# A root of a constant ahead of ScalarE's wait for the group norm

## The diff under test

ScalarE takes the root of the constant column eps16 into a new tile, root, which nothing reads. It does so in the step of each group that squares the centred values, ahead of that step's wait.

```diff
         def per_group(name, *shape):
             return [sb(f"{name}{g}", *shape) for g in range(NG)]
 
+        root = per_group("root", 1)
...
                 copy(flat(xv[g]), R[g][0], on(g, "ctx_x"))
                 yield
+
+                A(root[g][:], eps16[:], ACT.Sqrt)
                 act.wait_ge(*at(g, "gn_p", 1))
                 A(flat(gq[g]), R[g][0], ACT.Square).then_inc(on(g, "gsq"), 1)
                 yield
```

## What the kernel has to compute

```python
_, outs = jax.lax.scan(step, s0, seq)
y = outs.transpose(1, 0, 2, 3)
gm = jnp.mean(y, axis=-1, keepdims=True)
gv = jnp.mean((y - gm) ** 2, axis=-1, keepdims=True)
y = ((y - gm) * jax.lax.rsqrt(gv + EPS)).reshape(B, L, C) * gn_w + gn_b
x = x + y * g @ Wo.T
```

## The kernel as it stood

| what | before |
|---|---|
| time, median of 3 (lowest, highest) | 352.64 us (349.84, 357.07) |
| profiled execution's own time | 351.08 us |
| its span, slowest core (all 8) | 349.3 us (344.3 to 349.3) |
| chain that ended last | PE 66%, DVE 16%, ACT 7%, issue 6% |
| busy share of the span | PE 87%, DVE 63%, ACT 51%, POOL 35% |
| table loads on ScalarE | 9 of 1283 ns: L977 2, L1007 2, L1023 2, L1051 1, L883 1, L1033 1 |
| the root of 128x128 elements, L977 | 367 ns |
| the smallest activation, 128x2, L1051 | 204 ns |

### Profiler output for the unedited kernel

One profiled execution on the slowest core, in us unless ns is written; L12 is line 12 of the kernel. 1 busy time (PEld: TensorE's weight loads), 2 busy tenths in 40 slices (PEclk: granted clock), 3 DMA queues, 4 the chain that ended last, 5 costly groups with the idle time before them and its releaser, 6 DMA issues.

```text
span 349.3 us, 6455 instructions; the slowest of 8 cores (344.3 to 349.3 us)
## 1 busy us (share of the span) xinstructions
PE 304.7 (87%) x2430; PEld 223.1 (64%) x2430; DVE 218.4 (63%) x489; ACT 179.6 (51%) x488; POOL 123.0 (35%) x128
## 2 busy tenths in 40 slices
PE   2698999999799999999986999976798679797893
PEld 2575676676447777755554678835576557586781
DVE  1456655643756368989765559998758975484103
ACT  2059788877567566636932344426134444363342
POOL 6035644554353734242430430051027711450200
PEclk9999999999999999999998999996999989999998
DMA  8998920000000000000000000000000000000001
GB/s 174 280 286 221 339 65 3 1 2 0 2 0 2 2 2 0 2 0 3 0 3 0 0 2 0 2 2 0 3 0 2 3 0 2 2 0 2 0 0 63
DMA packets 6511, 12.82 MB, mean 37 GB/s; under 512 B 3408, under 2 KB 5584, under 8 KB 5968
## 3 DMA queue, kind: packets, MB, share of 16 engines
q1 hardware_dynamic: 6192, 11.96, 12.2%
q10 hardware_dynamic: 288, 0.44, 0.5%
HBM read 11.87 MB, written 0.52 MB: 35 GB/s over the span
## 4 chain that ended last, share of the span: by engine, by line
PE 66%; DVE 16%; ACT 7%; issue 6%; DMA 2%; SPq 1%; POOL 1%; DVEq 0%; ACTq 0%; POOLq 0%
PE psum L476 10%; PE psum L499 9%; PE psum L517 8%; PE psum L534 6%; PE psum L540 5%; PE psum L788 4%; PE psum L795 3%; PE psum L642 3%; ACT p L883 3%; DVE av L1350 2%; PE psum L470 2%; PE psum L482 2%; DMA fold_w<-in_wts_dram 2%; PE psum L757 2%; PE psum L528 1%
## 5 line engine op out<-in xcount | busy, mean ns | idle before, releaser
L1086 POOL TENSOR_TENSOR p<-p,rs 128x512 f32<-128x512 f32 x64 | 66.5, 1059 | 89.3 <-DVE rs L1250 89.3
L883 ACT ACTIVATE p<-psum,nm 128x256 f32<-128x256 f32 x128 | 59.2, 478 | 21.2 <-DVE nm L1242 16.3
L1242 DVE TENSOR_REDUCE nm<-psum 128x2 f32<-128x512 f32 x64 | 41.7, 679 | 27.8 <-PE psum L476 27.5
L499 PE MATMUL psum<-wts,p 128*128 128x128 f32 x256 | 39.0, 285 | 2.1 <-ACT pt L840 2.1
L499 PEld LDWEIGHTS psum<-wts,p 128*128 128x128 f32 x256 | 28.7, 144 | 16.9 <-issue 12.5
L476 PE MATMUL psum<-c_n,q 64*128 64x256 f32 x128 | 38.1, 424 | 1.2 <-ACT q L865 0.9
L476 PE MATMUL psum<-c_w,q 64*128 64x256 f32 x128 | 37.9, 423 | 0.6 <-ACT p L883 0.5
L840 ACT ACTIVATE pt<-psum 128x512 f32<-128x512 f32 x48 | 28.1, 602 | 19.3 <-PE psum L499 19.2
L517 PE MATMUL psum<-pt,v 128*64 128x256 f32 x256 | 31.6, 386 | 0.0
L476 PEld LDWEIGHTS psum<-c_n,q 64*128 64x128 f32 x128 | 23.2, 199 | 6.3 <-ACT q L865 2.2
L883 ACT ACTIVATION_READ_ACCUMULATOR p<-psum,nm 128x1 f32 x128 | 26.8, 210 | 0.0
(11 more groups left out here) (202 smaller groups left out, 604.9 us busy)
## 6 DMA issues: line engine op xcount, KB each, us to landing
wts<-in_wts_dram SPq DMA_DIRECT2D x1, 3072.0 KB, 19.0
wts<-in_wts_dram SPq DMA_DIRECT2D x1, 2240.0 KB, 16.4
wts<-in_wts_dram SPq DMA_DIRECT2D x1, 1664.0 KB, 8.6
wts<-in_wts_dram SPq DMA_DIRECT2D x1, 1536.0 KB, 10.4
x_n<-in_x_dram SPq DMA_DIRECT2D x4, 128.0 KB, 5.2
c_n<-in_ctx_dram SPq DMA_DIRECT2D x4, 128.0 KB, 4.7
c_w<-in_ctx_dram SPq DMA_DIRECT2D x4, 128.0 KB, 4.9
out_dram<-xh SPq DMA_DIRECT2D x2, 256.0 KB, 2.2
```

Of the source, the lines that this page charges most:

```text
L499: last = tr(turn_bank(i)[:, kt * C + qt * P:kt * C + (qt + 1) * P], p0[:, i % 4, qt, kt * P:(kt + 1) * P], ident)
L883: last = A(p0[:, i % 4, qt, :], use_banks(u)[e][:, qt * C:(qt + 1) * C], ACT.Exp, bias=nm0[:, i % 8, qt:qt + 1], accum_out=rs0[:, i % 8, q ...
L1086: GT(p, p, rs0[:, i % 8].unsqueeze(2).to_broadcast([P, 2, C]), ALU.mult).then_inc(l0_div, 1)
L1242: V.tensor_reduce(nm0[:, i % 8, :], two(use_banks(u)[e]), AX, ALU.max, negate=True).then_inc(l0_max, 1)
```

## Timing with the edit

Slower: a run takes 1.2% more time than it did.

| | before | after |
|---|---|---|
| median of 9 (lowest, highest) | 350.92 us (349.84, 358.26) | 357.92 us (353.46, 398.34) |
| profiled execution's own time | 351.08 us | 354.49 us |
| its span, slowest core (all 8) | 349.3 us (344.3 to 349.3) | 352.7 us (346.3 to 352.7) |
| chain that ended last | PE 66%, DVE 16%, ACT 7%, issue 6% | PE 65%, DVE 16%, ACT 8%, issue 6% |
| table loads on ScalarE | 9 | 9 |

The ratio of after to before is 1.0115, with a 95% interval of 1.0086 to 1.0145: the kernel became slower, by 3.0 to 5.1 us with 4.0 in the middle.

What follows compares the result with a forecast made beforehand. TensorE, running its queue in order, was taken to bound the kernel at group 0. At most +1.5 us there, less later slack and 0 to 0.3 in group 1, gave about +1.1 on 352.6: 353.7 us, range 350.8 to 356.6.

Steps and rivals of the forecast that it cites:

- nothing hides the load in group 0: Group 0, before the Square: ScalarE is busy with a copy until 169.70, so load (1.28 us) and root (about 0.20) delay the Square.
- the Square and the mean product behind it come about 1.5 us later: Group 0: Square ends at 171.81 instead of 170.19, mean product starts near 172.1, TensorE runs dry for about 1.5 us.
- the real root comes only 0.9 us later: Group 0, behind the Square: the root's load is gone there (1.28 us saved, partly under the product); what follows loses 0.9 to 1.5 us.
- in group 1 the load is hidden and the end gains 0 to 0.3 us: Group 1: 5.17 us of ScalarE idle hides the load; root about 0.7 us sooner, reciprocal waits for VectorE's subtraction until 237.84.
- the number of loads stays: ScalarE's table loads: the count is unchanged, since the exponentials want their table back afterwards as before.
- the Square needs no table of its own: Both groups' Square: against the slow rival of two more loads per group, up to 360 us; slower by over 2% had chance 0.03.
- the sum: Whole kernel: +1.5 us at most in group 0, less later slack, less 0 to 0.3 in group 1: about +1.1 us.
- later slack: After group 0: takes part of its loss; the quick rival had it take all and group 1's gain stay, 352.0 us, no separate chance.

## Review

### Why the prediction was right, and what it mis-sized

The forecast was 353.7 us, 1.1 us above before, in a range of 350.8 to 356.6, and within 2%. The direction held and the change stayed within 2%. The cost itself was about three times the forecast: 3.0 to 5.1 us by the ratio. Where no core's mean granted clock was under 0.97, the kernel after took 353.5 to 354.5 us. That the forecast time lies there is luck: it was put on top of a median of 352.6 us from three executions, where before has 350.9 over nine and 350.2 over seven others, and this start, about 2 us too high, made up for a cost that was about as much too low.

- That nothing hides the load in group 0, and that the Square and the mean product behind it come about 1.5 us later: right for the Square, 1.3 us for the mean product. ScalarE finished a copy just as the centring product was done, so load (1.28 us) and root (0.20) stood in front of the Square. The mean product came 3.4 us after the start of the centring product in place of 2.1, and TensorE stood still 1.20 us, not 1.5; the reciprocal's product came 1.5 us later. The Trainium skill, "ScalarE: Activation LUTs", section "What ACT_TABLE_LOAD costs", gives 1283 ns for a load, which the trace agrees with, and a further 1380 ns of drain for each switch of table, which the trace does not show: the copy ends at 171.34 and the load starts at 171.35, the load ends at 172.63 and the root starts at 172.65.
- That the real root comes only 0.9 us later, so that what follows loses 0.9 to 1.5: the root came about 0.75 us later (3.88 us after the centring product's start in place of 3.13), but VectorE, whose queue is in order, had been held by the Square as well and took the reciprocal 1.5 us later. The lower end of that span was never in reach.
- That in group 1 the load is hidden and the end gains 0 to 0.3 us: right, with 0. With the root in group 1 alone the kernel took 350.9 and 351.0 us, as before, since VectorE's own subtraction holds the reciprocal.
- That the number of loads stays, and the Square needs no table of its own: right. There are nine before and after, and none in front of the Square once the root's table was in.
- The step that failed is the sum: at most 1.5 us in group 0, of which later slack takes a part, so about 1.1. Slack took nothing. TensorE's clock falls from 2.4 to 1.2 GHz two or three times between the norm and the last layer in each core, and cores with the same pattern of falls needed about 1.5 us more from group 0's centring product to the end (176.2 us against 174.8, 178.7 against 177.2). And 1.5 us was no upper bound, for the kernel's time is that of the slowest of 8 cores, and the sum had no term for the clock: in the profiled executions five of 8 cores in place of two had a third fall, between 279 and 290 us, which costs 1.4 to 1.7 us each.

The main cause of the measured outcome is thus the table load in front of group 0's Square, where ScalarE had no idle time. With the root in group 0 alone the kernel took 353.8 us, as with the whole change; with a Copy in place of both Sqrts, so the same instructions without the moved load, 351.6 us (one execution each, beside 350.1 to 351.1 of before). The delay and not the load as such is what costs: copies in its place that held the Square for 1.1 us made the work from the norm to the end 1.1 to 1.3 us longer. The second part is lateness against the falls and rises of the clock: TensorE products of 1.4 us in place of the hold, so that TensorE did not stand still for them, made the kernel 0.78% slower (0.49 to 1.07%), again about 3 us, with the third fall in five of 8 cores. That the further third falls account for what the kernel's time lost beyond 1.5 us is argued from these counts and from their price in a core; no run took them away and kept the delay, and in the profiled execution of the kernel before the slowest core had a third fall as well.

What stays open: why a core has a third fall at one place of its work against the clock and not at another. The counts (4 of 22 cores without a delay of the norm, 18 of 32 with one) say that shifts of 1.1 to 1.5 us brought it to more cores. And it goes with where the first fall lies: counted from the centring product, less the delay, it began after 18.3 to 18.9 us in 19 cores, which all had the third fall, and after 16.3 to 17.0 us in 24, of which none had it. No run here shows the mechanism behind this, and other shifts may do the opposite.

### What to carry to other kernels

A table load that is taken early is worth its time only where the engine would otherwise wait: here it was free behind 5.17 us of idle time in group 1 and cost its full length in group 0, where the same line of code met no idle time. So a helper that serves two interleaved streams has to be judged in each, by the idle time in front of the instruction that would be held up. And behind its Square the load already ran beside TensorE's mean product, so there was only about 0.8 us to gain for the root even where all went well: in group 1 it started 1.14 us after the Square's start in place of 1.91.

Here, where the busiest engine runs its queue in order and its clock falls after some of its lulls, a delay passed to the end in full (1.5 us at an equal pattern of falls), and the time of the slowest of 8 cores grew by twice as much (about 3). Compare cores with the same pattern of clock falls before calling a difference a cost of the code, and look how much of a difference stands ahead of the changed step: of the 3.4 us between the two profiled spans 1.6 did.

### What the runs showed of the hardware

- A root of one column behind its load starts 0.02 us after the load ends, and the Square 0.11 us after the root's start; a one-column Copy in front of the Square holds it only 0.09 us. Such short activations are nearly free at this place, a table load is 1.28 us.
- When TensorE stood still for 4.20 us (three loads in front of the Square), its granted clock fell from 2.4 to 1.2 GHz in the stretch 172 to 176 us (a mean of 0.79) and was still 0.50 from 176 to 180, and 16 products took 3.68 us in place of 1.95; with 1.20 us of standing still it stayed at 1.00 in that place. The Trainium skill, "TensorE: Matmul & The Clock Gate", section "What's actually happening", has the array at 1.2 GHz when idle and at 2.4 GHz when busy; these rows agree with both levels. From the centring product to the end the median core then took 7.7 us more for 4.3 us of hold.
- The same kernel shows different patterns of clock falls on its 8 cores within one execution, and they are worth up to 2.5 us (174.7 to 177.2 us from group 0's centring product to the last layer's last product in the kernel before).
